# Cross-attention and an expert FFN on one core: a fourth z buffer and a new written-out order on every engine

## The chip, the cores and the metric

The kernel runs on one core of a Trainium2 chip. The metric is the device time of one execution in microseconds (us); lower is better. TensorE is also called PE, VectorE DVE, ScalarE ACT, GpSimd POOL and SyncE SP.

## What is computed

x and ctx are 8 batches of 256 tokens by 256 features, all float32. The reference, cut down:

```python
q, k, v = LN(x) @ w_q, ctx @ w_k, ctx @ w_v
x = x + softmax(causal(q @ k.T / 16)) @ v
xn = LN(x)                                   # called z in the kernel
losses[e, b] = (m2 . inv_var[e] - 2 m1 . (mu * inv_var)[e] + const[e]) / D   # m1, m2: means of xn, xn*xn over tokens
idx = argmin(losses, axis=0)                 # one of 8 experts per batch
h = relu(xn @ down_W[idx] + down_b[idx])
a = h @ up_W[idx] + up_b[idx]
x = x + xn @ base_W.T + base_b + a @ conv_W[idx].T + conv_b[idx]
```

## The kernel before

Each batch b is a chain of steps, and each step is a small Python function that emits its instructions on one engine. The order of the steps on each engine is written out by hand, one list for each engine; an engine takes its list strictly in order, and semaphores make it wait for the other engines. The lists interleave the eight batches. Every function that multiplies on TensorE goes through `mm` (line 857), so the rows tell steps apart by their tiles.

Precision is kept by splitting a float32 operand into a high part (written by ScalarE as fp32r, the functions `*_hi`) and a low part (a subtraction on VectorE or GpSimd, the functions `*_lo`); `mm_split` then makes three matmuls for one.

The steps of a batch on TensorE: `project_t` (x times the folded product of the query and key weights, into `ps_t`), `project_v`, `scores` (into `ps_s`), `transpose_p` (three transposes of the probabilities, also into `ps_s`), `attend`, `transpose_z` (the second layernorm's output, into `ps_z`), `base`, and for two batches at a time `losses`, then `down` and `expert`. `fold(j)` multiplies up and conv weights of two experts, once for each j of 0 to 3.

Between `scores(b)` and `transpose_p(b)` stands the softmax: `row_max(b)` on VectorE (two masked row maxima read from PSUM, and at line 618 `nmax`, a tiny product of the SBUF tiles `rmax` and `rs1`), then `exps(b)` on ScalarE (two exponentials with their sums). `rs1(b)` comes from `rstd1(b)` on GpSimd. After `transpose_p` ScalarE and VectorE make the two parts of the transposed probabilities (`pt_hi`, `pt_lo`); `scores(b+1)` waits for `pt_lo(b)`, because both use `ps_s`.

Between `transpose_z(b)` and the expert stand `z_hi(b)`, `z_lo(b)` and `z_squares(b)` (ScalarE, two squares with their sums); `transpose_z(b+1)` waits for `z_squares(b)`, and `losses(g)` for that of both its batches. Then `argmin(g)` (VectorE), `select_down(b)` (ScalarE copies the chosen down weights), `down(b)`, `relu(b)` (three ScalarE instructions), `h_lo(b)` (VectorE), `expert(b)` and `finish(b)`, after which SyncE stores the batch. The folded up weights pass through two small DMAs, one after the other, ahead of `expert(0)`.

The z tiles `zs` have DEEP = 3 buffers, used in turn. The last batch isn't split; its copies have tiles of their own, `v_last`, `p_last`, `z_last` and `d_last`.

Of the kernel before, what the change touches and what calls it, by code (L numbers as in the profile page):

```python
# [6 lines left out]
def xattn_ffn_program(nc, x, xT, ctxT, wqT, wkT, wv, base_wT, disc,  # L7
# [25 lines left out]
    P = 128  # L33
# [10 lines left out]
    DEEP = 3  # L44

    ctx = ExitStack()
    with ctx:
# [6 lines left out]
        def sem(name):  # L54
# [78 lines left out]
        h_f = sb("h_f", [P, DEEP, S])  # L133
        ha = sb("ha", [P, DEEP, S], f32r)
        hb = sb("hb", [P, DEEP, S], f32r)

# [34 lines left out]
                 "var2_ok negm_ok rs2_ok z_ok z_ready z_hi z_sq z_lo l_ready nloss_ok best_ok pick_ok dsel_ok "  # L171
# [70 lines left out]
        def _(pool):  # L242
# [79 lines left out]
            rstd2(0)  # L322
            normalize(0)
            rstd1(2)
            x_lo(3)
            c_lo(3)
            rstd1(3)
            wb_lo()
            x_lo(4)
            rstd2(1)  # L330
            normalize(1)
            rstd2(2)
            x_lo(5)
            normalize(2)
            c_lo(4)
            rstd1(4)
            rstd1(5)
            c_lo(5)
            rstd1(6)
            c_lo(6)  # L340
            x_lo(6)
            rstd2(3)
            normalize(3)
            x_lo(7)
# [4 lines left out]
            c_lo(7)  # L349
            rstd1(7)  # L350
# [5 lines left out]
        def _(act):  # L356
# [64 lines left out]
            def relu(b, e):  # L421

                act.wait_ge(q["h_ready"], b + 1)
                if b >= DEEP:
                    act.wait_ge(q["h_lo"], b - DEEP + 1)
                    act.wait_ge(q["y_ready"], b - DEEP + 1)
                bias = bd_sb[:, bass.ds(e, 1)]
                a.activation(ha[:, b % DEEP, :], h_ps[b], ACT.Relu, bias=bias).then_inc(q["h_hi"], 1)  # L428
                a.activation(h_f[R:2 * R, b % DEEP, :], h_ps[b][R:2 * R, :], ACT.Relu,  # L429
                             bias=bd_sb[R:2 * R, bass.ds(e, 1)]).then_inc(q["relu_ok"], 1)  # L430
                a.activation(hb[0:R, b % DEEP, :], h_ps[b][0:R, :], ACT.Relu,  # L431
                             bias=bd_sb[0:R, bass.ds(e, 1)]).then_inc(q["hb_ok"], 1)
# [52 lines left out]
            pt_hi(0)  # L485
            c_hi(2)
            v_hi(1)
            x_hi(2)
            exps(1)
# [3 lines left out]
            split_base_weights()  # L493
            x_hi(3)
            c_hi(3)
            x_hi(4)
            u_hi(0)
            exps(2)
            c_hi(4)
            pt_hi(2)  # L500
            t_hi(3)
            z_hi(0)
            split_down_weights()
            v_hi(3)
            x_hi(5)
            z_squares(0)
            z_hi(1)
            exps(3)
            z_squares(1)
            t_hi(4)  # L510
            pt_hi(3)
            z_hi(2)
            u_hi(1)
            u_hi(2)
            x_hi(6)
            z_squares(2)
            e0 = chosen(0)
            select_down(0, e0)
            c_hi(5)
            v_hi(4)  # L520
            e1 = chosen(1)
            exps(4)
            t_hi(5)
            c_hi(6)
            pt_hi(4)
            u_hi(3)
            x_hi(7)
            select_down(1, e1)
            relu(0, e0)
            v_hi(5)  # L530
            relu(1, e1)
            z_hi(3)
            exps(5)
            z_squares(3)
            pt_hi(5)
            t_hi(6)
            e2 = chosen(2)
            select_down(2, e2)
            exps(6)
            c_hi(7)  # L540
            z_hi(4)
            e3 = chosen(3)
            pt_hi(6)
            v_hi(6)
            select_down(3, e3)
            z_squares(4)
            t_hi(7)
            relu(2, e2)
            z_hi(5)
            relu(3, e3)  # L550
            z_squares(5)
            exps(7)
            v_hi(7)
            pt_hi(7)
# [5 lines left out]
            z_hi(6)  # L560
            relu(5, e5)
            z_squares(6)
            z_hi(7)
            z_squares(7)
            e6 = chosen(6)
# [7 lines left out]
        def _(dve):  # L573
# [84 lines left out]
            def h_lo(b):  # L658

                dve.wait_ge(q["relu_ok"], b + 1)  # L660
                dve.wait_ge(q["h_hi"], b + 1)
                sub_lo(ha[R:2 * R, b % DEEP, :], h_f[R:2 * R, b % DEEP, :], ha[R:2 * R, b % DEEP, :], q["h_lo"])
# [98 lines left out]
            pt_lo(0)  # L761
            t_lo(1)
            moments1(1)
            residual(0)
            keep_loss_constant()
            row_max(1)
            moments2(0)
            moments1(2)
            fold_sum(0)
# [4 lines left out]
            row_max(2)  # L774
            moments1(3)
            residual(1)
            fold_lo(0)
            fold_sum(1)
            pt_lo(2)
            moments2(1)  # L780
            residual(2)
            t_lo(3)
            moments2(2)
            z_lo(0)
            dw_lo()
            row_max(3)
            moments1(4)
            z_lo(1)
            moments1(5)
            fold_sum(2)  # L790
            v_lo(3)
            pt_lo(3)
            t_lo(4)
            argmin(0)
            z_lo(2)
            fold_lo(1)
            fold_lo(2)
            row_max(4)
            fold_sum(3)
            moments1(6)  # L800
            v_lo(4)
# [3 lines left out]
            fold_lo(3)  # L805
            moments2(3)
            v_lo(5)
            h_lo(0)
            residual(4)
            row_max(5)  # L810
            z_lo(3)
            h_lo(1)
            moments2(4)
            pt_lo(5)
            t_lo(6)
            argmin(1)
            row_max(6)
            residual(5)
            finish(0)
            moments2(5)  # L820
            z_lo(4)
            pt_lo(6)
            v_lo(6)
            finish(1)
            moments1(7)
            t_lo(7)
            h_lo(2)
            residual(6)
            z_lo(5)
            row_max(7)  # L830
            moments2(6)
            h_lo(3)
            argmin(2)
            inverse_sums(7)
            finish(2)
            last_tile(0)
            last_tile(1)
            h_lo(4)
            finish(3)
            z_lo(6)  # L840
            normalize_last()
            h_lo(5)
            finish(4)
            argmin(3)
            finish(5)
            h_lo(6)
# [6 lines left out]
        def _(pe):  # L853
# [123 lines left out]
            def base(b, tiles=range(QT)):  # L977
# [65 lines left out]
            def expert(b, e):  # L1043
# [6 lines left out]
                for m in range(QT):  # L1050
                    mm(y_ps[b][m], hb[0:R + 2, b % DEEP, m * P:(m + 1) * P], ub[0:R + 2, bass.ds(e, 1), :], False, False)
                    last = mm(y_ps[b][m], ha[:, b % DEEP, m * P:(m + 1) * P], ua[:, bass.ds(e, 1), :],
# [37 lines left out]
            fold(0)  # L1090
            transpose_p(0)
            project_v(1)
            loss_constant()
# [125 lines left out]
```

## Time and profile before

| | us |
|---|---|
| median of 3 runs (96.8 to 97.56) | 96.84 |
| the profiled execution's own time | 96.84 |
| its span, first to last instruction | 95.1 |
| TensorE matmuls busy | 86.6 (91% of the span) |
| VectorE busy | 68.4 (72%) |
| ScalarE busy | 63.6 (67%) |
| GpSimd busy | 48.4 (51%) |

The span is what the trace covers; 1.74 us of the execution's time lie around it. The granted clock of TensorE was 0.99 of full speed over the span, and the weights and inputs had all landed by slice 14 of the 40 equal slices of the span (about 33 us).

### The profile page before, as it was taken

The page shows a single profiled execution, that of the slowest core. Times are in us where ns is not written, and L with a number is a line of the kernel's source. Part 1 is how long each engine was busy: PE and PEld are TensorE (multiplying, and loading weights), DVE is VectorE, ACT ScalarE, POOL GpSimd, SP SyncE. Part 2 cuts the span into 40 slices and gives each one's busy share as a digit, 9 for nine tenths or more (in the row PEclk, how much of TensorE's full clock was granted, in tenths as well). Part 3 has the DMA queues.
Part 4 walks back from the last instruction along what each step waited for, and adds up shares of the span by engine and source line. Part 5 has one row for each costly group of instructions (what it writes and reads, how often), then busy time and mean ns, then how long its engine had stood idle before and what let it go on. Part 6 is the DMA issues. An engine that isn't in the chain of part 4 may idle for free. (4 is left out here: it accounts for less than half of the span.)

```text
span 95.1 us, 2171 instructions
## 1 busy us (share of the span) xinstructions
PE 86.6 (91%) x640; PEld 76.0 (80%) x640; DVE 68.4 (72%) x217; ACT 63.6 (67%) x183; POOL 48.4 (51%) x79
## 2 busy tenths in 40 slices
PE   4999899999998999799999988999997999979940
PEld 1378688998868997399999978999996998969720
DVE  4524757797999799989866878669989388713270
ACT  3226466537965776997999498298989737964830
POOL 7506920858869989980589943504933604000000
PEclk9999999999999999999999999999999999999996
DMA  2999999999999600000000270003200110330306
GB/s 38 318 319 368 360 344 354 354 377 355 350 348 350 210 4 0 10 0 0 0 0 10 62 159 0 3 0 110 94 26 0 47 63 0 117 110 0 110 3 218
DMA packets 12858, 13.29 MB, mean 140 GB/s; under 512 B 1096, under 2 KB 12400, under 8 KB 12784
## 3 DMA queue, kind: packets, MB, share of 16 engines
q1 hardware_dynamic: 12560, 12.91, 43.0%
q10 hardware_dynamic: 288, 0.26, 0.8%
q8 instruction: 5, 0.08, 0.3%
q14 instruction: 5, 0.04, 0.1%
HBM read 10.53 MB, written 2.10 MB: 133 GB/s over the span
## 5 line engine op out<-in xcount | busy, mean ns | idle before, releaser
L582 DVE BATCH_NORM_STATS2 stats<-x_sb 128x6 f32<-128x256 f32 x30 | 11.2, 413 | 1.2 <-DMA x_sb<-in_x 1.2
L247 POOL TENSOR_TENSOR cs<-cT_sb,cs 128x512 fp32r<-128x512 f32 x6 | 7.7, 1290 | 7.9 <-ACT cs L360 7.9
L857 PE MATMUL ps_t<-xs,mc 128*128 128x256 f32 x84 | 11.4, 285 | 0.3 <-DVE xs L578 0.3
L857 PEld LDWEIGHTS ps_t<-xs,mc 128*128 128x128 f32 x84 | 10.4, 189 | 0.7 <-DVE xs L578 0.7
L857 PE MATMUL ps_y<-wbs,zs 128*128 128x256 f32 x72 | 9.7, 281 | 0.0
L857 PE MATMUL ps_v<-wvs,cs 128*128 128x256 f32 x72 | 9.7, 283 | 0.0
L673 DVE SCALAR_TENSOR_TENSOR x_sb<-ps_o,rinv,x_sb 128x256 f32<-128x256 f32 x15 | 6.6, 480 | 4.0 <-PE ps_o L857 3.9
L272 POOL TENSOR_SCALAR var<-mom 128x2 f32<-128x2 f32 x8 | 1.8, 220 | 14.7 <-DVE mom L585 11.1
L857 PEld LDWEIGHTS ps_v<-wvs,cs 128*128 128x128 f32 x72 | 9.0, 188 | 0.0
L857 PE MATMUL ps_o<-vs,pts 128*128 128x256 f32 x63 | 8.8, 285 | 0.0
L857 PEld LDWEIGHTS ps_y<-wbs,zs 128*128 128x128 f32 x72 | 8.8, 188 | 0.0
L286 POOL TENSOR_SCALAR z<-x_sb,negm,rs 128x256 f32<-128x256 f32 x14 | 8.0, 576 | 1.0 <-issue 1.0
L247 POOL TENSOR_TENSOR xs<-xT_sb,xs 128x512 fp32r<-128x512 f32 x6 | 8.2, 1360 | 0.1
L857 PEld LDWEIGHTS ps_o<-vs,pts 128*128 128x128 f32 x63 | 8.0, 189 | 0.1
L390 ACT ACTIVATE prob<-prob,nmax,rs 128x128 f32<-128x128 f32 x8 | 3.9, 490 | 5.5 <-DVE nmax L618 5.5
L416 ACT ACTIVATE dsel<-dws 128x512 fp32r x7 | 4.4, 633 | 4.1 <-DVE pick L603 3.5
L857 PE MATMUL ps_s<-cs,ts 128*128 128x256 f32 x42 | 6.7, 296 | 0.0
L857 PE MATMUL ps_h<-zs,dsel 128*128 128x256 f32 x42 | 6.5, 291 | 0.1
L452 ACT ACTIVATE sq<-ps_z 128x256 f32<-128x256 f32 x14 | 5.3, 380 | 1.2 <-DVE zs L578 0.3
L442 ACT ACTIVATE zs<-ps_z 128x256 fp32r<-128x256 f32 x14 | 5.2, 378 | 1.4 <-PE ps_z L973 1.3
L428 ACT ACTIVATE ha<-ps_h,bd_sb 128x256 fp32r<-128x256 f32 x7 | 3.3, 476 | 4.1 <-PE ps_h L857 4.0
L857 PEld LDWEIGHTS ps_h<-zs,dsel 128*128 128x128 f32 x42 | 5.5, 189 | 0.5 <-issue 0.5
(155 smaller groups left out, 227.8 us busy)
## 6 DMA issues: line engine op xcount, KB each, us to landing
xT_sb<-in_xT SPq DMA_DIRECT2D x8, 256.0 KB, 6.9
cT_sb<-in_ctxT SPq DMA_DIRECT2D x8, 256.0 KB, 7.1
x_sb<-in_x SPq DMA_DIRECT2D x8, 256.0 KB, 7.1
cw_sb<-in_conv_wT SPq DMA_DIRECT2D x4, 512.0 KB, 6.3
out<-x_sb SPq DMA_DIRECT2D x7, 256.0 KB, 2.1
up_sb<-in_up_aug SPq DMA_DIRECT2D x2, 260.0 KB, 4.7
dw_sb<-in_down_w SPq DMA_DIRECT2D x1, 512.0 KB, 7.2
ua<-ua SPq DMA_DIRECT2D x1, 512.0 KB, 4.2
```

What stands on the lines that cost most here:

```text
L247: g.tensor_tensor(lo, src, raw(hi), ALU.subtract).then_inc(done, 1)
L272: g.tensor_scalar(var2[:, :], mom2[:, b, :, 1], 1.0, EPS, ALU.mult, ALU.add).then_inc(q["var2_ok"], 1)
L286: g.tensor_scalar(z[:, t, :], x2[:, b, t, :], negm[:, t:t + 1], rs2[:, b, t:t + 1], ALU.add, ALU.mult).then_inc(q["z_ok"], 1)
L390: a.activation(prob[:, 0:P], prob[:, 0:P], ACT.Exp, bias=nmax[:, b, 0:1], scale=rs1[:, b, 0:1], accum_out=rsum[:, b, 0:1]).then_inc(q["exp ...
L416: a.activation(dst, src.broadcast_to((P, 2 * KD, 2, R)), ACT.Copy).then_inc(q["dsel_ok"], 1)
L428: a.activation(ha[:, b % DEEP, :], h_ps[b], ACT.Relu, bias=bias).then_inc(q["h_hi"], 1)
L442: a.activation(dst, src, ACT.Copy, accum_out=pooled[:, b, k:k + 1]).then_inc(q["z_hi"], 1)
L452: a.activation(sq[:, :], src, ACT.Square, accum_out=pooled[:, b, KD + k:KD + k + 1]).then_inc(q["z_sq"], 1)
L582: v.bn_stats(stats[:, b % 2, t, :], src[:, b, t, :]).then_inc(st_ok, 1)
L673: v.scalar_tensor_tensor(out=x2[:, b, t, :], in0=o_ps[b][t], scalar=rinv[:, b, t:t + 1], in1=x_sb[:, b, t, :], op0=ALU.mult, op1=ALU.add). ...
L857: return t.matmul(dst, lhsT, rhs, start=start, stop=stop, skip_group_check=True)
```

## The change

No arithmetic is added or taken away. `zs` gets a fourth buffer (DEEP = 4), while the buffers of h stay three under a new name HD. The four tiles of the last batch lose their own memory and become names for tiles that are no longer read by then: `wkT_sb`, `wqT_sb`, `mc_f` and `wqc`. A new semaphore `base_ok` counts finished `base` steps, and `z_hi(b)` for b of 4 and above also waits until `base(b - 4)` is done.

All four written-out lists are new. TensorE's is in the diff below. The others, from the point where they differ:

```
ScalarE: v_hi1 c_hi2 x_hi2 u_hi0 exps1 v_hi2 pt_hi1 t_hi2 x_hi3 c_hi3 exps2 t_hi3 pt_hi2 x_hi4 x_hi5 v_hi3
 c_hi4 z_hi0 exps3 t_hi4 pt_hi3 split_base split_down u_hi1 z_sq0 v_hi4 z_hi1 c_hi5 exps4 t_hi5 x_hi6 z_sq1
 pt_hi4 x_hi7 c_hi6 u_hi2 v_hi5 c_hi7 exps5 select0 t_hi6 pt_hi5 z_hi2 relu0 z_sq2 u_hi3 select1 v_hi6 t_hi7
 exps6 z_hi3 pt_hi6 relu1 z_sq3 z_hi4 exps7 select2 z_sq4 select3 relu2 v_hi7 z_hi5 pt_hi7 relu3 z_sq5 z_hi6
 select4 select5 relu4 z_sq6 z_hi7 z_sq7 relu5 select6 select7 relu6 relu7
GpSimd: rstd1(2) x_lo3 c_lo3 rstd2(0) normalize0 x_lo4 rstd1(3) c_lo4 rstd2(1) normalize1 rstd1(4) x_lo5
 wb_lo rstd1(5) c_lo5 rstd2(2) x_lo6 normalize2 rstd1(6) c_lo6 rstd1(7) x_lo7 rstd2(3) normalize3 c_lo7
 rstd2(4) normalize4 rstd2(5) normalize5 rstd2(6) normalize6 rstd2(7)
VectorE: moments1(1) t_lo1 fold_sum0 moments1(2) row_max1 residual0 fold_lo0 moments2(0) pt_lo1 t_lo2 v_lo1
 v_lo2 row_max2 residual1 moments1(3) keep_loss_constant t_lo3 pt_lo2 fold_sum1 moments2(1) row_max3
 residual2 v_lo3 moments1(4) z_lo0 t_lo4 pt_lo3 moments1(5) moments1(6) row_max4 moments2(2) z_lo1 v_lo4
 dw_lo residual3 pt_lo4 t_lo5 fold_sum2 argmin0 row_max5 moments1(7) v_lo5 fold_lo1 moments2(3) pt_lo5 t_lo6
 z_lo2 fold_sum3 residual4 row_max6 moments2(4) fold_lo2 t_lo7 fold_lo3 residual5 z_lo3 pt_lo6 moments2(5)
 v_lo6 row_max7 argmin1 z_lo4 h_lo0 residual6 inverse_sums7 h_lo1 moments2(6) finish0 finish1 z_lo5 h_lo2
 h_lo3 last_tile0 argmin2 last_tile1 finish2 z_lo6 normalize_last finish3 h_lo4 argmin3 h_lo5 finish4 h_lo6
 finish5 h_lo7 finish6 finish_last0 finish_last1
```

```diff
@@ -41,7 +41,8 @@
     LOWEST = -3e38
     HI, LO = 0, 1
     WARM = 7
-    DEEP = 3
+    DEEP = 4
+    HD = 3
...
-        v_last = sb("v_last", [P, QT, D])
-        p_last = sb("p_last", [P, SC])
-        z_last = sb("z_last", [P, KD, S])
-        d_last = sb("d_last", [P, KD, 2, R])
+        v_last = wkT_sb
+        z_last = wqT_sb
+        p_last = mc_f[:, :, :].rearrange("p k n -> p (k n)")[:, 0:SC]
+        d_last = wqc[:, 0, :].rearrange("p (k a r) -> p k a r", k=KD, a=2)
         pts = sb("pts", [P, 2, SC], f32r)
         stats1 = sb("stats1", [P, 2, QT, 6])
         mom1 = sb("mom1", [P, B, QT, 2])
...
-                 "var2_ok negm_ok rs2_ok z_ok z_ready z_hi z_sq z_lo l_ready nloss_ok best_ok pick_ok dsel_ok "
+                 "var2_ok negm_ok rs2_ok z_ok z_ready z_hi z_sq z_lo l_ready nloss_ok best_ok pick_ok dsel_ok base_ok "
...
             def z_hi(b):
                 if b >= DEEP:
                     act.wait_ge(q["h_ready"], b - DEEP + 1)
+                    act.wait_ge(q["base_ok"], b - DEEP + 1)
                 for k in range(KD):
...
                 for m in tiles:
                     for k in range(KD):
                         if b == B - 1:
-                            mm(y_ps[b][m], z_last[:, k, m * P:(m + 1) * P], wb_sb[:, k, :], k == 0, False)
-                            continue
-                        mm_split(y_ps[b][m],
-                                 [zs[:, b % DEEP, h, k, m * P:(m + 1) * P] for h in (HI, LO)],
-                                 [wbs[h][:, k, :] for h in (HI, LO)], k == 0 and m == 0, False)
+                            last = mm(y_ps[b][m], z_last[:, k, m * P:(m + 1) * P], wb_sb[:, k, :], k == 0, False)
+                        else:
+                            last = mm_split(y_ps[b][m], [zs[:, b % DEEP, h, k, m * P:(m + 1) * P] for h in (HI, LO)],
+                                            [wbs[h][:, k, :] for h in (HI, LO)], k == 0 and m == 0, False)
+                    if m == QT - 1:
+                        last.then_inc(q["base_ok"], 1)
             def loss_constant():
...
             scores(0)
             first_v(1)
             project_t(1)
-            fold(0)
             transpose_p(0)
             project_v(1)
+            fold(0)
             loss_constant()
             attend(0)
             scores(1)
@@ -1099,73 +1102,73 @@
             fold(1)
             scores(2)
             attend(1)
+            project_t(3)
+            transpose_p(2)
+            project_v(3)
+            transpose_z(0)
+            scores(3)
+            attend(2)
+            project_t(4)
+            transpose_p(3)
             fold(2)
-            transpose_p(2)
-            transpose_z(0)
-            project_t(3)
-            attend(2)
-            project_v(3)
-            scores(3)
-            project_t(4)
+            project_v(4)
+            scores(4)
             transpose_z(1)
-            fold(3)
-            transpose_p(3)
-            losses(0)
-            transpose_z(2)
-            base(0)
-            scores(4)
-            project_v(4)
             project_t(5)
             attend(3)
+            fold(3)
             transpose_p(4)
-            down(0)
             project_v(5)
+            losses(0)
+            scores(5)
             attend(4)
-            base(1)
-            down(1)
-            scores(5)
-            transpose_z(3)
+            transpose_z(2)
             project_t(6)
             transpose_p(5)
+            down(0)
             project_v(6)
+            scores(6)
+            project_t(7)
+            transpose_z(3)
+            base(0)
+            attend(5)
+            transpose_p(6)
+            down(1)
+            base(1)
+            scores(7)
+            transpose_z(4)
             losses(1)
-            scores(6)
+            attend(6)
+            project_v(7)
+            down(2)
+            transpose_z(5)
+            transpose_p(7)
             expert(0, chosen(0))
-            attend(5)
-            transpose_z(4)
             expert(1, chosen(1))
-            transpose_p(6)
-            project_t(7)
-            down(2)
+            down(3)
             base(2)
-            attend(6)
-            transpose_z(5)
-            down(3)
-            scores(7)
-            project_v(7)
+            attend(7)
             losses(2)
+            transpose_z(6)
             expert(2, chosen(2))
-            transpose_p(7)
             base(3)
-            attend(7)
             down(4)
             base(4, (0,))
-            transpose_z(6)
             expert(3, chosen(3))
-            down(5)
             base(4, (1,))
-            expert(4, chosen(4))
             transpose_z(7)
             base(5)
+            down(5)
+            losses(3)
+            expert(4, chosen(4))
             base(6, (0,))
-            losses(3)
             base(6, (1,))
-            base(7, (0,))
             expert(5, chosen(5))
             down(6)
             down(7)
+            base(7, (0,))
+            expert(6, chosen(6))
             base(7, (1,))
-            expert(6, chosen(6))
             expert(7, chosen(7))
```

## Rows read from the trace of the kernel before

**Rows 1.** Busy time by engine of one stretch (busy us, instructions, granted clock, DMA).
```profile
47.50:71.50 24.00, 23.21 (x197) 22.38 (x197) 19.33 (x61) 19.61 (x61) 14.02 (x24) 1.00 0.18 46
```

**Rows 2.** TensorE in time order (start us, us, what), 13 to 28 us.
```profile
13.49 1.89 PE L857 MATMUL ps_h<-cw_sb,up_sb 128*65 128x256 f32 x8
...
19.58 1.60 PE L857 MATMUL ps_v<-wvs,cs 128*128 128x256 f32 x12
21.02 1.58 PE L857 MATMUL ps_t<-xs,mc 128*128 128x256 f32 x12
22.44 0.49 PE L937 MATMUL ps_s<-ident,prob 128*128 128x128 f32 x3
22.77 1.89 PE L857 MATMUL ps_y<-cw_sb,up_sb 128*65 128x256 f32 x8
24.49 0.61 PE L857 MATMUL ps_s<-cT_sb,t_f 128*128 128x128 f32 x4
...
25.65 1.24 PE L857 MATMUL ps_o<-vs,pts 128*128 128x256 f32 x9
26.73 1.89 PE L857 MATMUL ps_y<-cw_sb,up_sb 128*65 128x256 f32 x8
```

**Rows 3.** TensorE in time order, its waits [idle, what ended it].
```profile
28.93 0.55 PE L937 MATMUL ps_s<-ident,prob 128*128 128x128 f32 x3 [0.31 <-ACT prob L392]
...
39.23 0.55 PE L937 MATMUL ps_s<-ident,prob 128*128 128x128 f32 x3 [0.26 <-ACT prob L392]
40.19 0.35 PE L857 MATMUL ps_h<-tab_m,pooled 128*2 128x8 f32 x8 [0.40 <-ACT sq L452]
...
47.75 0.55 PE L937 MATMUL ps_s<-ident,prob 128*128 128x128 f32 x3 [0.17 <-ACT prob L392]
...
57.31 0.55 PE L937 MATMUL ps_s<-ident,prob 128*128 128x128 f32 x3 [0.62 <-ACT prob L392]
...
73.32 0.38 PE L857 MATMUL ps_y<-ub,hb 66*128 x1 [0.53 <-DVE ha L578]
...
84.77 0.35 PE L857 MATMUL ps_z<-tab_m,pooled 128*2 128x8 f32 x8 [0.52 <-ACT sq L452]
...
91.25 0.38 PE L857 MATMUL ps_y<-ub,hb 66*128 x1 [0.61 <-ACT hb L431]
```

**Rows 4.** VectorE in time order, parts of row_max(1) and row_max(2).
```profile
20.46 0.16 DVE L618 SCALAR_TENSOR_TENSOR nmax<-rmax,rs 128x2 f32<-128x2 f32 x1
...
25.85 0.29 DVE L612 CUSTOM_DVE_ANT_0 prob<-ps_s,mask 128x128 f32<-128x128 f32 x1 [0.19 <-PE ps_s L857]
...
26.53 1.14 DVE L618 SCALAR_TENSOR_TENSOR nmax<-rmax,rs 128x2 f32<-128x2 f32 x1
```

**Rows 5.** GpSimd in time order, 24 to 28 us.
```profile
24.06 0.19 POOL L262 TENSOR_SCALAR var<-mom 128x2 f32<-128x2 f32 x1
...
25.12 1.30 POOL L247 TENSOR_TENSOR xs<-xT_sb,xs 128x512 fp32r<-128x512 f32 x1
26.37 1.28 POOL L247 TENSOR_TENSOR cs<-cT_sb,cs 128x512 fp32r<-128x512 f32 x1
```

**Rows 6.** ScalarE in time order, exps(0), exps(2), and 65.7 to 69.1 us.
```profile
13.69 0.19 ACT L392 ACTIVATION_READ_ACCUMULATOR prob<-prob,nmax,rs 128x1 f32 x1
...
27.71 0.50 ACT L390 ACTIVATE prob<-prob,nmax,rs 128x128 f32<-128x128 f32 x1 [0.77 <-DVE nmax L618]
...
65.77 0.38 ACT L452 ACTIVATE sq<-ps_z 128x256 f32<-128x256 f32 x1
...
66.73 0.38 ACT L360 ACTIVATE t_f<-ps_t 128x256 f32<-128x256 f32 x1
...
67.26 0.49 ACT L428 ACTIVATE ha<-ps_h,bd_sb 128x256 fp32r<-128x256 f32 x1
...
69.01 0.39 ACT L442 ACTIVATE zs<-ps_z 128x256 fp32r<-128x256 f32 x1 [0.27 <-PE ps_z L973]
```

**Rows 7.** The page, DMA issues (KB each, us to landing).
```profile
ua<-ua SPq DMA_DIRECT2D x1, 512.0 KB, 4.2
```

More of the change, by code:

```diff
@@ L485, in _ @@
             pt_hi(0)
+            v_hi(1)
             c_hi(2)
-            v_hi(1)
             x_hi(2)
+            u_hi(0)
             exps(1)
@@ L492, in _ @@
             t_hi(2)
[L493 removed]
             x_hi(3)
             c_hi(3)
+            exps(2)
+            t_hi(3)
+            pt_hi(2)
             x_hi(4)
[L497 to L498 removed]
+            x_hi(5)
+            v_hi(3)
             c_hi(4)
[L500 to L501 removed]
             z_hi(0)
[L503 to L507, printed above, removed]
             exps(3)
[L509 removed]
             t_hi(4)
             pt_hi(3)
[L512 removed]
+            split_base_weights()
+            split_down_weights()
             u_hi(1)
[L514 to L518, printed above, removed]
+            z_squares(0)
+            v_hi(4)
+            z_hi(1)
             c_hi(5)
[L520 to L521 removed]
             exps(4)
             t_hi(5)
+            x_hi(6)
+            z_squares(1)
+            pt_hi(4)
+            x_hi(7)
             c_hi(6)
[L525 removed]
+            u_hi(2)
+            v_hi(5)
+            e0 = chosen(0)
+            c_hi(7)
+            e1 = chosen(1)
+            exps(5)
+            select_down(0, e0)
+            t_hi(6)
+            pt_hi(5)
+            z_hi(2)
+            relu(0, e0)
+            z_squares(2)
             u_hi(3)
[L527 removed]
             select_down(1, e1)
[L529 to L530 removed]
+            v_hi(6)
+            t_hi(7)
+            exps(6)
+            z_hi(3)
+            pt_hi(6)
             relu(1, e1)
[L532 to L533 removed]
             z_squares(3)
[L535 to L536 removed]
+            z_hi(4)
+            exps(7)
             e2 = chosen(2)
             select_down(2, e2)
[L539 to L541 removed]
             e3 = chosen(3)
[L543 to L544 removed]
+            z_squares(4)
             select_down(3, e3)
[L546 to L547 removed]
             relu(2, e2)
+            v_hi(7)
             z_hi(5)
+            pt_hi(7)
             relu(3, e3)
             z_squares(5)
[L552 to L554 removed]
+            z_hi(6)
             e4 = chosen(4)
@@ L761, in _ @@
             pt_lo(0)
+            moments1(1)
             t_lo(1)
-            moments1(1)
+            fold_sum(0)
+            moments1(2)
+            row_max(1)
             residual(0)
-            keep_loss_constant()
-            row_max(1)
+            fold_lo(0)
             moments2(0)
-            moments1(2)
-            fold_sum(0)
             pt_lo(1)
@@ L774, in _ @@
             row_max(2)
+            residual(1)
             moments1(3)
-            residual(1)
-            fold_lo(0)
+            keep_loss_constant()
+            t_lo(3)
+            pt_lo(2)
             fold_sum(1)
-            pt_lo(2)
             moments2(1)
+            row_max(3)
             residual(2)
-            t_lo(3)
+            v_lo(3)
+            moments1(4)
+            z_lo(0)
+            t_lo(4)
+            pt_lo(3)
+            moments1(5)
+            moments1(6)
+            row_max(4)
             moments2(2)
-            z_lo(0)
+            z_lo(1)
+            v_lo(4)
             dw_lo()
[L786 to L801, printed above, removed]
             residual(3)
@@ L804, in _ @@
             t_lo(5)
-            fold_lo(3)
-            moments2(3)
[L807 to L813, printed above, removed]
+            fold_sum(2)
+            argmin(0)
+            row_max(5)
+            moments1(7)
+            v_lo(5)
+            fold_lo(1)
+            moments2(3)
             pt_lo(5)
             t_lo(6)
-            argmin(1)
-            row_max(6)
-            residual(5)
+            z_lo(2)
+            fold_sum(3)
+            residual(4)
+            row_max(6)
+            moments2(4)
+            fold_lo(2)
+            t_lo(7)
+            fold_lo(3)
+            residual(5)
+            z_lo(3)
+            pt_lo(6)
+            moments2(5)
+            v_lo(6)
+            row_max(7)
+            argmin(1)
+            z_lo(4)
+            h_lo(0)
+            residual(6)
+            inverse_sums(7)
+            h_lo(1)
+            moments2(6)
             finish(0)
[L820 to L823, printed above, removed]
             finish(1)
-            moments1(7)
-            t_lo(7)
+            z_lo(5)
             h_lo(2)
[L828 to L831, printed above, removed]
             h_lo(3)
+            last_tile(0)
             argmin(2)
-            inverse_sums(7)
+            last_tile(1)
             finish(2)
[L836 to L839, printed above, removed]
             z_lo(6)
             normalize_last()
+            finish(3)
+            h_lo(4)
+            argmin(3)
             h_lo(5)
             finish(4)
-            argmin(3)
+            h_lo(6)
             finish(5)
-            h_lo(6)
             h_lo(7)
```

51 lines of the change are left out of this document (25 added, 26 removed).

## The prediction, made before the changed kernel ran

> **What bounds the kernel now.** I read the busy line first: TensorE works for 91% of the span, and no instruction of it is added or removed, so the change can only win or lose TensorE's idle time. Next I read TensorE's instructions in time order, and took those that carry an idle time. After the start-up there are eight, and their idle times add up to 0.31 + 0.26 + 0.40 + 0.17 + 0.62 + 0.53 + 0.52 + 0.61 = 3.42 us [rows 3]. The reader is to see what ends them: four times the exponentials of ScalarE (`exps`, ahead of `transpose_p`), twice the squares (`z_squares`, ahead of `losses`), twice `relu` or `h_lo` (ahead of `expert`). None is ended by a DMA, and none by a z buffer.
>
> The idle figure is too small for what a wait costs, since steps overlap when they follow without a wait. From start to start a step takes, in us: `project_v` 1.44, `project_t` 1.42, `transpose_p` 0.33, `fold` 1.72, `scores` 1.16, `attend` 1.08 [rows 2]. After the fold at 26.73 the transpose could have begun at 28.45; it began at 28.93, 0.48 later, where the row says 0.31 [rows 2, 3]. So each wait costs 0.17 more than its idle figure, and the eight cost 3.42 + 8 x 0.17 = 4.8 us. `expert(6)` at 89.9 looks held back by its `relu` too, without an idle time to its name; I estimate 0.4 for it, about what one of the eight costs. So 5.2 us is what a perfect order could win.
>
> Third, ScalarE and VectorE in the stretch where the waits stand: of 24.0 us TensorE is busy 23.2, ScalarE 19.6, VectorE 19.3 [rows 1]. Both have about 4 us of slack in 24; they aren't the bound, but a step in the wrong place of their lists makes a wait.
>
> **How I cost the new lists.** I walked through the four lists by hand, with the prices above for TensorE, and from the rows 1.28 for a `c_lo` or `x_lo` and 1.06 for `rstd1` on GpSimd [rows 5], 0.68 from the start of `row_max` to its `nmax` [rows 4], 0.53 for `t_hi`, about 0.95 for `z_squares` and 1.37 for `relu` (three of some 0.46) [rows 6], and 1.22 from the start of `exps` to the transpose that it releases (27.71 to 28.93) [rows 3, 6]. Other copies and selects of ScalarE I put at 0.4 to 0.5, a `z_hi` at 0.72 (two of 0.39 less their overlap, with their sums), `base` at 1.43 like a projection, `down` and `losses` at 0.71 and 0.28: estimates by their size. Part by part:
>
> **The softmax covers.** The softmax takes 0.04 + 0.68 + 0.16 + 0.04 + 1.22 = 2.14 from the end of `scores`, which lies 0.16 behind the start of the next step, so 2.3 us of other TensorE work must stand between `scores(b)` and `transpose_p(b)`. The new list has there: b = 1 `project_v` and `project_t` (2.86); b = 2 and 3 `attend` and `project_t` (2.50 each); b = 4 `transpose_z`, `project_t`, `attend`, `fold` (about 4.7); b = 5 `attend`, `transpose_z`, `project_t` (2.9); b = 6 five pieces (about 4.4 with `base` at 1.43); b = 7 more than 5. All seven covers suffice, those of b = 2 and 3 by 0.2 only. The first is worse than before: `exps(0)` ends at 13.88 [rows 6], and with `fold(0)` moved behind, TensorE stands at `transpose_p(0)` at 13.49 and waits until 13.93. **New wait: 0.44.** What was hidden behind `fold(0)` isn't now.
>
> **nmax and GpSimd.** `nmax(2)` took 1.14 instead of the 0.16 of `nmax(1)` [rows 4]. It began at 26.53 and ended at 27.67; GpSimd's `c_lo` ran from 26.37 to 27.65 [rows 5]. So a small VectorE instruction, which reads two SBUF tiles, sat until the GpSimd instruction had ended. The Trainium skill, "SBUF — State Buffer", section "SBUF: two separate sides", gives this as a rule: a VectorE instruction with two SBUF inputs and a GpSimd instruction that reads SBUF exclude each other for a whole instruction, whoever starts first. The trace agrees to 0.02 us; by the page every `nmax` in such a place is exposed, and without it the sum below would be 1.2 us lower.
>
> In the new order `row_max(2)` starts at about 26.3 (`scores(2)` begins at 24.9), `nmax` at 27.0, and `c_lo(3)` runs 26.2 to 27.5. `exps(2)` then ends at 28.8 where the transpose is due at 28.6: **wait 0.3**. For b = 3: `scores(3)` ends at 32.1, `nmax` is due at 32.8; `x_lo(4)` ends at 31.6 (its `x_hi(4)` ends at 30.3), `rstd1(3)` at 32.65, and `c_lo(4)` runs 32.7 to 33.95. If `nmax` comes 0.1 behind the start of `c_lo`, as my times say, `exps(3)` ends at 35.3 with the transpose due at 34.4: **wait 0.9**. If it comes ahead, the wait is 0. These are the two ends; I take 0.9, the side on which the times fall. For b = 4 to 7 `exps` is late on ScalarE anyway or the cover has 0.6 and more to spare: 0.
>
> **ScalarE from 48 to 71.** From `exps(5)` to `z_squares(5)` the new list holds 21.2 us (3 `exps` 3.3, 4 `relu` 5.5, 4 `z_squares` 3.8, 4 `z_hi` 2.9, 4 selects 2.1, `t_hi`, `pt_hi`, `v_hi`, `u_hi` 3.6), and TensorE's from `transpose_p(5)` to `losses(2)` holds 21.1. ScalarE begins 1.9 ahead and has to wait for TensorE some 2.2 us inside. What comes out: `transpose_z(4)`, `transpose_z(5)` and `down(3)` arrive within 0.1 of their releasers (together 0.05), and `losses(2)` waits for `z_squares(5)`, which stands behind `relu(2)`, `v_hi(7)`, `z_hi(5)`, `pt_hi(7)` and `relu(3)`: **wait 0.63**. The old waits of 57.31 and 73.32 go: `exps(5)` no longer has `z_hi(3)` and `relu(1)` ahead of it, and `h_lo(2)` is done long before `expert(2)`.
>
> **The end.** Before, `losses(3)` began 3.24 behind `transpose_z(7)`; with `relu(5)` behind `z_squares(7)` in ScalarE's list it can begin 2.5 behind it, and `base(5)` and `down(5)` fill just that. From `losses(3)` to `expert(7)` the chain argmin, select, `down(6)`, two `relu` took 91.25 - 84.77 = 6.5 [rows 3]; the new order has 6.3 of TensorE work in between and small waits at `expert(6)` (0.25) and `expert(7)` (0.15): **0.4**. The stores behind it stay.
>
> **Edits at nothing.** `base_ok`: `base(b - 4)` stands ahead of `transpose_z(b)` in TensorE's list for b = 4 to 7, and `z_hi(b)` waits for that transpose anyway, so the new wait never ends last. The fourth buffer is what lets `z_hi(5)` (due at 68) precede `base(2)` (ends at 69.7); it has no other price. The shared homes were read last before 12 us. Copies of the folded row: the slower copy lands in 4.2 [rows 7], two take at most 8.4; `fold_lo(3)` ends at 57.3, `expert(0)` is due at 66.4, so 0.7 is left at worst. Earlier `x_hi(5)`, `moments1(5)` and `(6)`: all inputs have landed by 33, and the earliest, `x_hi(5)` at 30.2, reads the sixth of eight batches; I take 0, and 1 us if it had to wait.
>
> **Sum.** Old waits 5.2, new ones 0.44 + 0.3 + 0.9 + 0.05 + 0.63 + 0.4 = 2.7: the span goes from 95.1 to 92.6. With 1.74 around the span that is 94.3, and as the profiled execution took the median of the runs, 94.3 is also the forecast for the median.
>
> **Rivals.**
> 1. `nmax(3)` slips ahead of `c_lo(4)`: one term less, 95.1 - 5.2 + 1.8 = 91.7, time 93.4. For it: the two starts lie 0.1 apart in a walk of 20 us. Against: both hang on the same earlier steps, so that they drift together. Chance 0.19.
> 2. The waits come back elsewhere: my prices are the smallest of each kind, and hand-offs lose more than that wherever an engine isn't ready early. If 2 us of such losses come on top (each of the covers of b = 2, 3 and 5 short by another 0.3 to 0.6, and `pt_lo(6)`, due only 0.3 ahead of `scores(7)`), the time is 96.3, the same as before within 1%, which is about what a measurement of this kernel can tell from no change. Chance 0.14. In it is the case that the fourth buffer was the whole point and nothing waited for a z buffer before.
> 3. Slower: ScalarE becomes the bound from 48 to 71. Costed in the same way, its old list held 19.0 us of work in the 23.75 from 47.6 to 71.3, 80%. The new stretch asks for 21.2 in 23.4, 91%. If the hand-offs don't let it be busier than 77%, the stretch takes 27.5 instead of 23.4, and the time is 94.3 + 4.1 = 98.4. It decides for slower by over 1% from 27.0 on, that is below 78.5%. For it: TensorE waits in this stretch for `z_squares`, `relu` and `exps` in turn, and ScalarE for TensorE; every late link is paid in full. Against: much of its old idle time was waiting for steps that now come earlier, such as the pick of `argmin(1)`. Chance 0.08.
>
> **How the numbers follow.** The forecast has the remaining 0.59, with a range of its own of 93.5 to 95.6. The range for 8 in 10 reaches down past rival 1 to 92.8 (the sum without the 0.9 and with the 0.63 at `losses(2)` gone, rounded) and up past rival 2 to 96.6. Faster by over 1% (under 95.87) are the forecast but a little, and rival 1: 0.76. Within 1% are rival 2 and the rim of the forecast: 0.16. Slower: 0.08.
>
> **What the new profile would show.** `transpose_p(0)` at 13.9 with an idle time of 0.3 to 0.4 behind ScalarE. `nmax(2)` of about 0.7 and `nmax(3)` of about 1.2, each ending with a `c_lo` of GpSimd, and the transposes behind them waiting at 28.9 and 35. No wait of TensorE from 36 to 60 over 0.2. `losses(2)` waiting for the squares. `transpose_z(7)` at 78 to 79 where it was at 81.5. Less than 0.1 us put down to `base_ok`. I would be wrong if TensorE waits repeatedly for ScalarE between 48 and 71 and ScalarE is busy over 90% there, or if ScalarE waits for an input DMA around 30.

## The result, and the profile after

The changed kernel takes 96.39 us in the median of 12 runs (95.13 to 96.9), the kernel before 97.56 in the median of 12 (96.36 to 97.89): ratio 0.9869, with a 95% interval of 0.9819 to 0.9918. The time lies in the range that was given, but the gain is 1.3% where 2.6% was forecast. The new profile has a span of 93.3 us (before 95.1) for a time of 95.13. Medians in this document are of all executions of a kernel; a ratio leaves out those over 1.5% above the fastest of their kernel, so that it can differ a little from the ratio of the medians.

TensorE in time order, after. The brackets at the end of a line are the idle time before a step and what ended it; "issue" means nothing that the profile shows:

```profile
11.34 1.76 PE L859 MATMUL ps_t<-xs,mc 128*128 128x256 f32 x12
13.38 0.55 PE L939 MATMUL ps_s<-ident,prob 128*128 128x128 f32 x3 [0.28 <-ACT prob L393]
...
26.68 1.57 PE L859 MATMUL ps_t<-xs,mc 128*128 128x256 f32 x12
28.50 0.55 PE L939 MATMUL ps_s<-ident,prob 128*128 128x128 f32 x3 [0.25 <-ACT prob L393]
...
32.98 1.57 PE L859 MATMUL ps_t<-xs,mc 128*128 128x256 f32 x12
35.05 0.55 PE L939 MATMUL ps_s<-ident,prob 128*128 128x128 f32 x3 [0.50 <-ACT prob L393]
...
49.23 1.68 PE L859 MATMUL ps_t<-xs,mc 128*128 128x256 f32 x12
51.11 0.55 PE L939 MATMUL ps_s<-ident,prob 128*128 128x128 f32 x3 [0.21 <-ACT prob L393]
...
63.26 0.63 PE L975 MATMUL ps_z<-ident,z 128*128 128x128 f32 x4 [0.16 <-ACT sq L454]
...
68.10 0.49 PE L939 MATMUL ps_s<-ident,prob 128*128 128x128 f32 x3
68.99 0.39 PE L859 MATMUL ps_y<-ub,hb 66*128 x1 [0.40 <-issue]
...
70.00 0.38 PE L859 MATMUL ps_y<-ub,hb 66*128 x1 [0.27 <-issue]
...
74.35 0.66 PE L975 MATMUL ps_z<-ident,z 128*128 128x128 f32 x4
75.08 0.38 PE L859 MATMUL ps_y<-ub,hb 66*128 x1
...
79.61 0.38 PE L975 MATMUL ps_s<-ident,z 128*128 128x128 f32 x2
...
82.24 0.35 PE L859 MATMUL ps_z<-tab_m,pooled 128*2 128x8 f32 x8
83.06 0.39 PE L859 MATMUL ps_y<-ub,hb 66*128 x1 [0.48 <-issue]
```

Of the eight waits of [rows 3] three are left in kind, those of `transpose_p(2)`, (3) and (5); that of `transpose_p(4)` and those for `relu` and `h_lo` are gone, and of the waits for squares one of 0.16 is left, now at `transpose_z(4)`. New is `transpose_p(0)`, as forecast, and new are three that nobody forecast: `expert(0)`, (1) and (4) wait for nothing but "issue".

VectorE and GpSimd at b = 3 and b = 5, after:

```profile
32.79 1.00 DVE L620 SCALAR_TENSOR_TENSOR nmax<-rmax,rs 128x2 f32<-128x2 f32 x1
...
40.64 0.16 DVE L620 SCALAR_TENSOR_TENSOR nmax<-rmax,rs 128x2 f32<-128x2 f32 x1
...
48.67 1.17 DVE L620 SCALAR_TENSOR_TENSOR nmax<-rmax,rs 128x2 f32<-128x2 f32 x1
```

```profile
32.48 1.29 POOL L248 TENSOR_TENSOR cs<-cT_sb,cs 128x512 fp32r<-128x512 f32 x1
...
48.55 1.28 POOL L248 TENSOR_TENSOR cs<-cT_sb,cs 128x512 fp32r<-128x512 f32 x1
```

Each long `nmax` began during a `c_lo` and ended with it (33.79 beside 33.77, 49.84 beside 49.83), as in [rows 4, 5].

**The start has to be taken out first.** `project_t(1)` began at 11.97 before and at 11.34 after, though no step ahead of it was changed. Here is `x1_lo`, the same VectorE instruction, before and then after:

```profile
10.21 1.71 DVE L578 TENSOR_TENSOR xs<-xT_sb,xs 128x512 fp32r<-128x512 f32 x1 [1.22 <-ACT xs L360]
```

```profile
10.27 0.69 DVE L580 TENSOR_TENSOR xs<-xT_sb,xs 128x512 fp32r<-128x512 f32 x1 [0.99 <-ACT xs L361]
```

GpSimd's low part of the value weights began at 10.10 before and at 10.32 after, so that it came 0.11 ahead of `x1_lo` in one and 0.05 behind it in the other. From `project_t(1)` to the end of the span the two profiles take 83.1 and 82.0 us. I call this the rest, and compare profiles by it; with two profiles of either kernel it is 83.1 and 83.5 before, 82.0 and 81.7 after. So it repeats within about 0.4 us, and a difference of rests is no surer than that where a kernel has one profile. The two kernels differ by about 1.5 us. Below, a rest is set against the middle of the two: 83.3 for before, 81.85 for the changed kernel.

### The profile page after: what moved, and what is told of

Same layout as the page of the kernel before. It is cut to its first block, busy times and chain, and to the rows that moved or that the text cites. A ratio compares the mean times of both kernels' runs of the same rounds, so it can differ in the third digit from the quotient of the medians.

```text
span 93.3 us, 2170 instructions
## 1 busy us (share of the span) xinstructions
PE 86.2 (92%) x640; PEld 76.0 (81%) x640; DVE 68.8 (74%) x217; ACT 63.5 (68%) x183; POOL 48.3 (52%) x79
## 4 chain that ended last, share of the span: by engine, by line
PE 77%; DVE 8%; issue 5%; ACT 5%; DVEq 0%; ACTq 0%
PE ps_y L859 23%; PE ps_v L859 13%; PE ps_s L859 9%; PE ps_t L859 8%; PE ps_h L859 8%; PE ps_o L859 7%; DVE nmax L620 4%; PE ps_s L939 3%; PE ps_z L975 3%; ACT prob L393 2%; PE ps_z L859 1%; DVE prob L616 1%; ACT prob L391 1%; ACT sq L454 1%; DVE zs L580 1%
## 5 line engine op out<-in xcount | busy, mean ns | idle before, releaser
L273 POOL TENSOR_SCALAR var<-mom 128x2 f32<-128x2 f32 x8 | 2.7, 342 | 11.5 <-DVE mom L587 6.0
L277 POOL TENSOR_TENSOR rs<-var,half_neg 128x2 f32<-128x2 f32 x8 | 6.0, 753 | 0.1
L707 DVE TENSOR_TENSOR x_sb<-ps_y,x_sb 128x512 f32<-128x512 f32 x6 | 4.1, 689 | 2.6 <-PE ps_y L859 2.5
L580 DVE TENSOR_TENSOR ha<-h_f,ha 64x256 fp32r<-64x256 f32 x8 | 3.4, 422 | 3.6 <-ACT h_f L430 3.4
L859 PE MATMUL ps_s<-cT_sb,t_f 128*128 128x128 f32 (+1 forms) x36 | 5.9, 292 | 0.0
```

The lines of the kernel that those rows point to most:

```text
L277: g.tensor_tensor(rs2[:, b, :], var2[:, :], half_neg[:, :], ALU.pow).then_inc(q["rs2_ok"], 1)
L580: v.tensor_tensor(lo, src, raw(hi), ALU.subtract).then_inc(done, 1)
L707: v.tensor_tensor(x2[:, b, :, :], y, x2[:, b, :, :], ALU.add).then_inc(q["fin_ok"], 1)
L859: return t.matmul(dst, lhsT, rhs, start=start, stop=stop, skip_group_check=True)
```

## The experiments

Each job timed its kernels against the kernel before in rounds on one chip; differences within a job are safer than between jobs (the same kernel measured 0.9488 in one and 0.9631 in another). The 14 rows are runs of 12 kernels, that before and the changed one among them.

| kernel | median us | ratio to before (95%) | profile: span, start of `project_t(1)`, rest |
|---|---|---|---|
| job 1: changed kernel again | 95.88 | 0.9859 (0.9809 to 0.9909) | 94.1, 12.36, 81.7 |
| early_load | 94.95 | 0.9770 (0.9717 to 0.9823) | 92.7, 12.22, 80.5 |
| nmax_scalar | 94.53 | 0.9648 (0.9587 to 0.9709) | 93.4, 13.14, 80.3 |
| both | 92.60 | 0.9488 (0.9428 to 0.9548) | 92.2, 13.13, 79.1 |
| job 2: buffers_only | 98.04 | 1.0073 (1.0027 to 1.012) | 96.3, 12.86, 83.4 |
| three_buffers | 100.78 | 1.0316 (1.0254 to 1.0379) | 99.1, 13.04, 86.1 |
| before_nmax_scalar | 97.16 | 0.9945 (0.9908 to 0.9983) | 94.4, 11.86, 82.5 |
| both_and_start | 93.16 | 0.9563 (0.9504 to 0.9622) | 90.9, 11.50, 79.4 |
| job 3: both_again | 93.59 | 0.9631 (0.9543 to 0.972) | 91.5, 12.31, 79.2 |
| both_fold_first | 94.01 | 0.9708 (0.9646 to 0.977) | 92.9, 13.32, 79.6 |
| both_warm9 | 93.84 | 0.9642 (0.9558 to 0.9726) | 92.0, 12.98, 79.0 |
| job 4: before_itself | 97.60 | 1.0022 (0.9985 to 1.0059) | 94.8, 11.31, 83.5 |
| homes_only | 97.75 | 1.0002 (0.9963 to 1.004) | 96.4, 13.19, 83.2 |
| buffers_again | 97.62 | 1.0034 (0.9989 to 1.0079) | 96.6, 13.22, 83.4 |

**The changed kernel again.** 

> The changed kernel as it is, beside its variants. The first profile had a span of 93.3 us, while most of its executions had 94.2 to 95.1. Theory A (a lottery at the start and at the softmaxes: who is first, a VectorE instruction that reads two SBUF tiles, or a GpSimd one): a profile of a usual execution shows x1_lo at 10.2 us taking about 1.7 instead of 0.7, and transpose_p(0) at about 13.9. Theory B (something spread over the whole run): every stage a little longer, project_t(1) at 11.3 as before. Time by both 96.0 to 96.8.

Theory A holds, but it isn't all: `x1_lo` took 1.70, and `project_t(1)` was later still than in the profile before, at 12.36, with the first matmuls on the key weights slower (see the end). The rest is that of the first profile (81.7 beside 82.0), which speaks against theory B.

**Reading the expert's number early.**

```diff
             project_v(6)
+            n0, n1 = chosen(0), chosen(1)
             scores(6)
...
-            expert(0, chosen(0))
-            expert(1, chosen(1))
+            expert(0, n0)
+            expert(1, n1)
```

Likewise `n2, n3` behind `base(2)`, `n4, n5` behind `base(3)`, `n6, n7` behind `base(6, (1,))`.

> TensorE reads the number of the chosen expert into a register some steps ahead of expert(b), not right before it; nothing else changes. Theory A (the read costs about 1 us between the last step that waited and the matmul that uses the number, and three of them are exposed, at expert(0), (1) and (4), 0.5 each): 1.0 to 1.5 us faster than the changed kernel beside it, the three idle times marked issue gone, losses(2) waiting 0.3 to 0.5 more. Rival (those idle times hide a wait for relu or h_lo): the same time, the idle times at the same places, now put down to another engine.

The rest falls by 1.35 us, the median by 0.9: theory A by the rest, a little less by the median. TensorE of this kernel at the same place:

```profile
68.26 0.63 PE L975 MATMUL ps_z<-ident,z 128*128 128x128 f32 x4
68.72 0.49 PE L939 MATMUL ps_s<-ident,prob 128*128 128x128 f32 x3
68.97 0.36 PE L859 MATMUL ps_y<-ub,hb 66*128 x1
```

`expert(0)` follows its predecessor after 0.25, where it took 0.89 in the changed kernel (68.10 to 68.99). No idle time marked issue is left. The 0.3 to 0.5 more that I expected at `losses(2)` came elsewhere: `down(3)`, `attend(7)` and `losses(2)` are each 0.1 late, and `expert(5)` 0.3. What the read is shows in the changed kernel's instructions on line 1044 (ns min/median/max, first and last start):

```profile
L1044 PEldq TENSOR_LOAD <-pick x8: 300/303/490, 67.7 to 88.4; - x8
L1044 PEldq FUSED_REGOPS  x8: 151/151/165, 68.2 to 88.8; - x8
```

TensorE's sequencer reads `pick` from memory and works out an address with it; it starts this at 67.7, right when it gets past the wait of `transpose_z(5)` (begun at 67.63), and the matmul that uses the address comes 1.3 us later. The steps ahead of it are issued by then and last 0.9. Only this first read takes 0.49. Those of `expert(1)`, (2) and (4) take 0.30 to 0.31; they start at 69.1, 74.2 and 82.2, about when the step ahead of them begins, and the matmul follows 0.9 later each time. So `expert(2)` pays for its read too, without an idle time to its name: 75.08 is 0.4 later than the 0.36 of a `transpose_z` behind 74.35. Before, the read of `expert(0)` began at 59.7, during `scores(6)`, and its matmul came at 60.84, 0.07 later than it could have. That of `expert(2)` was late even then. It began at 72.5, and the matmul came at 73.32; `h_lo(2)`, to which [rows 3] put that wait, ended at 73.21. The two end almost together, so by these times the wait would have been nearly as long without `h_lo`; no run shows it by itself.

**nmax by a scalar operand.**

```diff
-                v.scalar_tensor_tensor(out=nmax[:, b, :], in0=rmax[:, b, :], scalar=-1.0, in1=rs1[:, b, :],
-                                       op0=ALU.mult, op1=ALU.mult).then_inc(q["nmax_ok"], 1)
+                v.tensor_scalar(nmax[:, b, 0:1], rmax[:, b, 0:1], rs1[:, b, 0:1], -1.0, ALU.mult, ALU.mult)
+                v.tensor_scalar(nmax[:, b, 1:2], rmax[:, b, 1:2], rs1[:, b, 1:2], -1.0,
+                                ALU.mult, ALU.mult).then_inc(q["nmax_ok"], 1)
```

> nmax(b) made by two VectorE instructions that read rmax as a tensor and rs1 as a per-partition scalar, in place of one that reads two tensors. Theory A (only a second tensor input makes VectorE wait for GpSimd): both take 0.1 to 0.2 each at every b, transpose_p(2), (3) and (5) come 0.2, 0.6 and 0.4 earlier, in all 0.8 to 1.2 us faster than the changed kernel beside it. Rival (the wait is for something else, or a scalar operand counts as an input too): nmax(3) and nmax(5) still end with a GpSimd instruction at about 1.0 us, and the time is the same or 0.2 slower.

VectorE of this kernel at b = 3, and GpSimd beside it:

```profile
34.28 0.21 DVE L620 TENSOR_SCALAR nmax<-rmax,rs 128x1 f32<-128x1 f32 x1
34.41 0.21 DVE L621 TENSOR_SCALAR nmax<-rmax,rs 128x1 f32<-128x1 f32 x1
```

```profile
34.13 1.30 POOL L248 TENSOR_TENSOR cs<-cT_sb,cs 128x512 fp32r<-128x512 f32 x1
```

Both run straight through `c_lo(4)`; all 16 take 0.20 to 0.22. The rest falls by 1.55, the median by 1.35, and by the ratios it is about 2: theory A, and more than the 0.8 to 1.2 expected. From start to start the three waits had cost 0.4, 0.65 and 0.46, which is 1.5. TensorE's waits in this kernel, the first of them at the dummy matmuls of the start (us in total, times, longest):

```profile
PE ps_y L860 <- DVE warm L745: 1.2, 1, 1.2
PE ps_y L860 <- issue: 1.1, 3, 0.5
PE ps_s L940 <- ACT prob L393: 0.5, 1, 0.5
PE ps_t L860 <- DVE xs L580: 0.4, 1, 0.4
PE ps_z L976 <- ACT sq L454: 0.2, 1, 0.2
```

Of the softmaxes only the first still ends a wait.

**Both.** 

> The two edits together. If both theories hold and the gains add up, 1.8 to 2.7 us faster than the changed kernel beside it, 93.5 to 94.6; if ScalarE is the bound from 48 to 71 us, as the slower rival of the prediction has it, the second gain is lost in a longer wait at losses(2) and transpose_z, and it is no faster than the better of the two alone.

The gains add up: 2.75 us by the rest, where the two edits alone gave 1.35 and 1.55. By the medians it is 3.3 us, more than their sum and than the 1.8 to 2.7 expected; the start, which differs between executions, is in the medians and not in the rest. ScalarE isn't the bound between 48 and 71 us.

**The same nmax in the kernel before.** 

> The kernel before with nmax made by the two instructions that read rs1 as a scalar. If the lock costs the old order what its rows show (0.98 at b = 2, which made the wait of 0.48 there, and 0.2 at b = 5), it is 0.5 to 0.7 us faster than before; the new order then gains more over the old one without the lock (about 2 us) than with it (1.2). Rival (the two orders pay the same for the lock): 1.3 us faster than before, as much as the same edit gave the changed kernel.

0.55% or 0.5 us, and 0.8 by the rest: the first theory. By the rest, with one profile of each, the new order gains 82.5 - 80.3 = 2.2 us over the old one without the lock, and 1.5 with it. So the change paid the lock about 0.8 us more than the old order did.

**The buffers by themselves.** Old order, and all of the diff but the lists.

> The old order on every engine with the new buffers: four of z, the last batch's copies in old tiles, and base_ok with its wait. The prediction's theory (no wait before was ended by a z buffer, and base_ok never ends last): the same as before within 0.3 us, the same eight waits. Rival (the wait on base_ok binds in the old order, or the shared tiles cost something): slower by 0.5 or more, with ScalarE waiting at a z_hi; or the buffers alone bring part of the gain, 0.5 or more faster.

The rest is 83.4, that of before, with the same waits and 0.27 at `down(2)`; the time was 0.7% longer. The later job took this kernel again, and one that differs from it by one line:

```diff
-    DEEP = 4
+    DEEP = 3
```

That is homes_only.

> The old order with the new buffers once more (1.0073 with an interval of 1.0027 to 1.012 in the first job). Theory (lottery): within 0.3% of before this time. Rival (the buffers cost 0.6 us in the old order, which is then half of what the change failed to bring): 1.005 to 1.010 again.

> The old order, three z buffers, but the last batch's copies in the old weights' tiles, and base_ok. Theory (the 0.6 us that the buffers cost in the old order are the lottery at the start): ratio to before 0.997 to 1.003. Rival (the shared tiles cost it, since the layout of the memory behind them moves): 1.005 to 1.010, project_t(1) at about 12.9.

> The kernel before, timed against itself as the null of this comparison: ratio 1.000, the interval over 1. Its profile's start of project_t(1) is a further sample of the start with the old tiles (11.97 and 11.86 so far): by the theory that the start is a lottery, anywhere from 11.3 to 13.3; by the rival that the new tiles lengthen it, about 11.9 again.

The repeat gives 1.0034, half of it gives 1.0002, and the null 1.0022, all with 1 in the interval; after the start all five profiles of the old order with the old `nmax` take 83.1 to 83.5. So neither part costs anything measurable behind the start. Whether the new layout makes a late start likelier stays open: the three profiles with the old tiles have `project_t(1)` at 11.3 to 12.0, those with the new ones at 11.5 to 13.3 in 12 of 13, and at 11.34 in one. The times say little for it: homes_only and buffers_again have medians of 97.75 and 97.62 beside 97.60 for before_itself, and the slowest execution of before_itself, 98.25, would have `project_t(1)` at 13.2 (an estimate: 98.25 less the rest of 83.3 and 1.75 around the span).

**Three buffers in the new order.** The same one-line edit, in the changed kernel.

> The new order with three z buffers instead of four (the wait of z_hi(b) then is for base(b - 3)). By the walk of the prediction z_hi(5) now waits for the end of base(2), about 1.8 us later than it could run, with pt_hi(7), relu(3), z_squares(5) and losses(2) behind it: 1.5 to 2.5 us slower than the changed kernel, so as slow as before or slower. Rival (the fourth buffer is of no use here either): the same as the changed kernel, 95.9 to 96.4.

4.9 us slower in the medians (other jobs), 4.3 by the rest, where 1.5 to 2.5 was expected. ScalarE at `z_hi(5)` and TensorE at `attend(7)`:

```profile
74.44 0.38 ACT L444 ACTIVATE zs<-ps_z 128x256 fp32r<-128x256 f32 x1 [3.10 <-issue]
```

```profile
75.71 0.70 PE L859 MATMUL ps_o<-wkT_sb,mc_f 128*128 128x256 f32 x2 [1.36 <-ACT mc_f L361]
...
78.02 0.35 PE L859 MATMUL ps_h<-tab_m,pooled 128*2 128x8 f32 x8 [0.75 <-ACT sq L454]
...
82.69 0.98 PE L859 MATMUL ps_h<-zs,dsel 128*128 128x256 f32 x6 [1.56 <-ACT dsel L417]
```

`z_hi(5)` stands 3.1 us; the row names nothing, but it starts at 74.44, when `base(2)` (from 72.80, 1.55 long) has ended, and that is its one added condition. Each step behind it in ScalarE's list hands the delay to another step of TensorE. The fourth buffer brings nothing by itself, but the new order can't do without it.

**The start.** GpSimd's `wvs` made to wait for `x1_lo`, on top of both edits:

```diff
             pool.wait_ge(q["wv_hi"], 1)
+            pool.wait_ge(q["x1_lo"], 1)
```

> The changed kernel with the early reads and the scalar nmax, and GpSimd's low part of the value weights told to wait for VectorE's x1_lo, so that x1_lo can't be held for 1 us by it. If that lottery at the start makes the spread of the executions, they now agree within 0.5 us, transpose_p(0) comes 0.5 to 1.0 earlier than where it was lost, and the median is 0.3 to 0.8 below the kernel with both edits (92.6). Rival (the spread comes from the arrival of the first inputs, and the wait only delays GpSimd and the DMAs queued behind the bias): the same median or up to 0.5 slower, the same spread.

`x1_lo` took 0.69, as meant. But the median isn't lower (93.16 beside 92.60 and 93.59 of both in jobs of their own), and the executions spread over 1.6 us (92.62 to 94.18), where those of both spread over 2.1 and 1.6. The rival holds. Then both edits without this wait, and `WARM = 9` in place of 7:

> Both edits, and nine instead of seven of the dummy matmuls ahead of the first real one, 0.43 us each. If the half pace of the first real matmuls ends earlier for it, they start 0.86 later but never run slowly: the first profile steps at 0.44 a pair, and the spread of the executions shrinks to 1 us or less, median 0.3 lower to 0.3 higher. Rival (the pace changes at a time of its own, whatever ran ahead): the start simply moves, 0.3 to 0.9 slower, the same spread.

93.84 beside 93.59, spread 1.7 beside 1.6: the rival, with the move itself absorbed, since the first real matmuls began at 5.02 instead of 4.71 and the inputs behind them came no earlier.

**The term of fold(0).**

```diff
             project_t(1)
+            fold(0)
             transpose_p(0)
             project_v(1)
-            fold(0)
```

> The changed kernel with both edits once more, as what the next two are compared with: 92 to 93, with executions from about 91.9 to 94.0. The spread then is that of the start: how long TensorE's first matmuls run at half their pace (0.44 us or 0.85 us a pair) and who is first at x1_lo, up to 1.8 us between the profiles so far in the start of project_t(1).

> Both edits, and fold(0) again ahead of transpose_p(0) on TensorE, as in the kernel before. The prediction's term of 0.44 for moving it (a wait for exps(0) that the fold used to hide): the idle time before transpose_p(0) (0.46 in the last profile) gone and 0.4 to 0.6 us faster than both edits alone. Rival (pt_lo(0), 1 us later by 1.7 us of fold less the wait, then stands in front of attend(0) instead): the same time, the wait now at attend(0) or project_v(1).

The wait at `transpose_p(0)` is gone, and nothing is gained (94.01 beside 93.59; rest 79.6 beside 79.2). It stands elsewhere, though not where the rival had it:

```profile
23.34 1.68 PE L860 MATMUL ps_t<-xs,mc 128*128 128x256 f32 x12 [0.59 <-POOL xs L248]
```

`v_hi(1)`, ahead of `c_hi(2)` in the new list of ScalarE, needs `project_v(1)`, now behind the fold; `c_lo(2)` and `x_lo(2)` follow late. So moving the fold back by itself wins nothing.

## Why the prediction was off

- **What bounds the kernel** held: the waits of TensorE decide, and those that were to go, went, but for 0.4 at `expert(2)`.
- **The first cover**: 0.44 forecast. From start to start `transpose_p(0)` came about 0.5 late (13.38, with 1.52 for `project_t(1)` by the old rate). Right.
- **nmax at b = 2 and 3**: forecast 0.3 and 0.9, ended by a `c_lo` each. Measured 28.50 - (26.68 + 1.42) = 0.4 and 35.05 - (32.98 + 1.42) = 0.65. Mechanism and places right. The Trainium skill, "SBUF — State Buffer", section "SBUF: two separate sides", gives the exclusion as a rule, and the long `nmax` in the first profiles of both kernels agree with it to 0.02 us.
- **nmax at b = 5**: forecast 0, because the cover was said to have 0.6 to spare. The lock held it 1.0 and the wait was 51.11 - (49.23 + 1.42) = 0.46. `c_lo(6)` ran from 48.55 to 49.83. A term put at nothing that measured 0.5.
- **ScalarE from 48 to 71**: forecast 0.05 at the transposes and `down(3)`, and 0.63 at `losses(2)`. Measured 0.3 and 0.2 at `transpose_z(4)` and (5), and 0.1 at `losses(2)`: 0.6 in all, near the 0.7 forecast, differently placed. The two waits of `expert` gave ScalarE some time to catch up; without them `down(3)`, `attend(7)` and `losses(2)` lose 0.3 more (early_load).
- **The step that failed: `expert` was costed as its matmuls only.** The walk put a price on the steps of the list alone and saw nothing between them, but `chosen(b)`, a read of memory by TensorE's sequencer, moves with `expert`. At `expert(0)`, (1) and (4) it costs 0.6, 0.4 and 0.5 from start to start, and 0.4 at `expert(2)`, whose old wait was counted among those that go. Of these 1.9 us, reading early gave 1.35 by the rest. This is the largest part of what was missing.
- **The sum.** 2.5 forecast; less 1.35 for the reads and 0.5 for `nmax(5)`, plus 0.25 for `nmax(3)`, leaves 0.9. Measured: 1.5 by the rest, 1.2 in the medians. From start to start the eight old waits do come to 4.8, and `expert(6)` to 0.25 where I had 0.4. What the sum lacked are three places of the old order without an idle time to their name, here with the step ahead of each:

```profile
34.99 1.57 PE L857 MATMUL ps_t<-xs,mc 128*128 128x256 f32 x12
36.62 0.63 PE L973 MATMUL ps_z<-ident,z 128*128 128x128 f32 x4
...
68.31 0.60 PE L973 MATMUL ps_z<-ident,z 128*128 128x128 f32 x4
68.88 0.95 PE L857 MATMUL ps_h<-zs,dsel 128*128 128x256 f32 x6
...
79.12 0.28 PE L857 MATMUL ps_y<-ua,ha 128*128 x1
79.53 0.95 PE L857 MATMUL ps_h<-zs,dsel 128*128 128x256 f32 x6
```

By what the steps ahead of them take where nothing waits (`project_t` 1.42, `transpose_z` 0.36, the last matmul of `expert` 0.12) they lost 0.2, 0.2 and 0.3, and the new order loses 0.1 at most at those steps. With this 0.7 the sum comes to 1.6, near the 1.5 of the rest. That is a reckoning from rows, which leaves out smaller losses in both orders, and no run tests these three by themselves.

- **Base of the sum.** The profile before was one of its faster executions (96.84 beside a median of 97.56 over 12 runs), and I had taken that as the level of the median. Of the 2.1 by which 94.3 missed, 0.7 is this, and 1.4 the gain.
- **Rivals.** Slower by ScalarE as the bound: refuted by the kernel with both edits, whose rest is 2.75 lower with ScalarE's list as it was; and in the changed kernel ScalarE was busy for 19.6 of the 23.0 us from 48 to 71, 85%. `nmax(3)` slipping ahead: didn't happen in either profile. The waits coming back elsewhere, with 96.3, is nearest to the 96.39 measured, but mostly not for its reason: of the covers it names only that of b = 5 was short by more than forecast, and the reads aren't in it. Part of the match is luck, by the base of the sum. `base_ok` at nothing and the inputs in time: right.

## What to carry to other kernels

Before an order is judged, list for each engine what its sequencer does by itself (register reads, waits), and put a read of memory into a register behind a long step that has no wait in front of it, well ahead of its use. Where a short VectorE instruction on the critical chain reads two tensors from SBUF, look at what GpSimd runs at that moment, or give it one of them as a per-partition scalar. And profile a kernel twice before adding up fractions of a microsecond: take the difference from a common point behind the start.

The two edits together gave the fastest kernel of this study: 92.60 and 93.59 us in two jobs, ratios of 0.9488 and 0.9631 to the kernel before.

## What the runs showed of the hardware

- A VectorE instruction with a tensor and a per-partition scalar from SBUF isn't held by GpSimd (0.20 to 0.22 us in all 16 of nmax_scalar), one with two tensors is (up to 1.26 us in buffers_again, for work of 0.16).
- Where a number read into TensorE's registers was waited for, the matmul that uses it came 1.3 us behind the start of the read at the first one (0.49 of it the read itself) and 0.9 at the others (0.30 to 0.31).
- TensorE's first real matmuls ran at half their pace for a time that differs between executions, though the row of that stretch shows a granted clock of 1.00, the higher of its two levels (2.4 GHz). The first pair took 0.67 us in the profile before and 1.19 in that of both. From start to start the pairs took 0.51, 0.43 and 0.43 in the first and 0.98, 0.85 and 0.69 in the second. The last row below has the engines' busy time from 5 to 6 us, TensorE's first, then the granted clock, the DMA share and GB/s:

```profile
4.45 1.19 PE L860 MATMUL ps_t<-wkT_sb,wqc 128*128 128x256 f32 x2
...
5.00:6.00 1.00, 1.00 (x4) 0.81 (x3) 0.01 (x1) 0.00 (x0) 0.00 (x0) 1.00 1.07 350
```

This and who comes first at `x1_lo` move `project_t(1)` between 11.3 and 13.3 us, about as much as the times themselves spread. What sets the length of the slow stretch stays open.
